# Attention with one product per head that gives values and the sum of the probabilities together

**Trace summary.** How to read it: one execution, slowest core, us unless ns; L and a number is a source line. 1 busy time by engine, 2 the same in 40 slices (tenths; PEclk the granted TensorE clock), 3 DMA queues, 4 the chain that set the end, 5 groups by cost and what they waited for, 6 DMA issues and landing times.

```text
span 207.2 us, 5302 instructions; the slowest of 8 cores (204.4 to 207.2 us)
## 1 busy us (share of the span) xinstructions
PE 189.4 (91%) x2094; PEld 148.8 (72%) x2094; DVE 129.3 (62%) x373; ACT 92.8 (45%) x248; POOL 81.4 (39%) x110
## 2 busy tenths in 40 slices
PE   7499779999999999999999999899999889999880
PEld 2257534578789999999998776745686656978770
DVE  0348657834688685444845862696665395786874
ACT  2057431187454667555465334311627204727320
POOL 8324671325127947989767421010001010114271
PEclk9759999999999999999999999999999999999998
DMA  5915447026100210070022000332002200000001
GB/s 103 264 65 164 136 122 219 33 74 172 51 2 3 67 73 3 4 280 5 2 70 85 0 3 3 104 127 78 5 5 83 77 3 3 3 0 5 0 0 51
DMA packets 10248, 13.20 MB, mean 64 GB/s; under 512 B 1584, under 2 KB 7664, under 8 KB 10224
## 3 DMA queue, kind: packets, MB, share of 16 engines
q1 hardware_dynamic: 10224, 12.87, 20.5%
HBM read 7.78 MB, written 0.26 MB: 39 GB/s over the span
## 4 chain that ended last, share of the span: by engine, by line
PE 69%; DVE 14%; DMA 6%; issue 3%; ACT 3%; POOL 2%; SPq 2%; DVEq 0%; POOLq 0%; ACTq 0%
PE pair L731 10%; PE pair L425 7%; PE pair L575 6%; PE pair L427 6%; PE pair L426 6%; PE pair L586 5%; PE pair L589 4%; PE pair L752 4%; PE pair L538 3%; DMA plain<-in_plain 3%; DVE row_max L1045 2%; PE pair L672 2%; PE pair L571 2%; PE pair L433 2%; DVE xT L1051 2%
## 5 line engine op out<-in xcount | busy, mean ns | idle before, releaser
L919 POOL TENSOR_TENSOR work<-work 128x256 f32<-128x256 f32 (+1 forms) x56 | 41.1, 735 | 35.7 <-DVE work L1140 21.3
L425 PE MATMUL pair<-xT_hi,w_lo 128*128 128x256 f32 (+1 forms) x116 | 37.2, 321 | 0.6 <-DVE work L1140 0.5
L834 ACT ACTIVATE work<-pair 128x256 f32<-128x256 f32 (+1 forms) x58 | 22.2, 382 | 33.2 <-PE pair L427 32.8
L1140 DVE SCALAR_TENSOR_TENSOR work<-work,pair 128x256 f32<-128x256 f32 (+1 forms) x58 | 23.5, 416 | 19.0 <-ACT work L835 18.9
L427 PE MATMUL pair<-xT_lo,w_hi 128*128 128x256 f32 (+1 forms) x116 | 32.6, 281 | 0.0
L426 PE MATMUL pair<-xT_hi,w_hi 128*128 128x256 f32 (+1 forms) x116 | 32.5, 280 | 0.0
L877 POOL TENSOR_TENSOR rstd<-var,half 128x2 f32<-128x2 f32 x12 | 8.3, 690 | 61.6 <-DVE var L968 61.6
L1045 DVE TENSOR_REDUCE row_max<-pair 128x8 f32<-128x1024 f32 x24 | 28.5, 1219 | 6.2 <-PE pair L538 6.0
L752 PE MATMUL pair<-busy 128*128 128x512 bf16 x90 | 28.1, 410 | 1.3 <-POOL half L871 1.3
L813 ACT ACTIVATE work<-pair 128x1024 f32<-128x1024 f32 (+1 forms) x30 | 25.0, 851 | 7.3 <-PE pair L575 7.0
L731 PE MATMUL pair<-plain,work 128*128 128x128 f32 (+1 forms) x192 | 27.5, 275 | 0.0
(11 more groups left out here) (139 smaller groups left out, 275.4 us busy)
## 6 DMA issues: line engine op xcount, KB each, us to landing
raw<-in_split SPq DMA_DIRECT2D x8, 352.0 KB, 4.0
k_stack<-parts SPq DMA_DIRECT2D x18, 128.0 KB, 2.2
q_stack<-parts SPq DMA_DIRECT2D x18, 128.0 KB, 2.1
plain<-in_plain SPq DMA_DIRECT2D x3, 384.0 KB, 3.4
plain<-in_plain SPq DMA_DIRECT2D x2, 320.0 KB, 5.4
raw<-in_split SPq DMA_DIRECT2D x2, 320.0 KB, 3.8
plain<-in_plain SPq DMA_DIRECT2D x2, 256.0 KB, 4.2
plain<-in_plain SPq DMA_DIRECT2D x1, 392.0 KB, 3.5
```

The source lines that it names most:

```text
L425: mm(out, wl, hi, start=True, stop=False)
L919: po.tensor_tensor(g.hidden_of(s, u)[0:n, :], g.gate[0:n, i, :], g.up[0:n, i, :], ALU.mult).then_inc(s.hid.sem, 1)
L1140: stt(g.gate[0:rows, u % DEEP, :], g.gate[0:rows, u % DEEP, :], 1.0, g.GATE[u % 2][0:rows, :], ALU.add, ALU.mult).then_inc(s.silu.sem, 1)
```

**Starting point.**

| | before |
|---|---|
| median of 3 runs | 209.81 us (209.2 to 216.38) |
| the profiled execution: time, span of its slowest core | 209.04 us, 207.2 us |
| spans of the cores | 204.4 to 207.2 us |
| mean granted TensorE clock of the cores | 0.981 to 0.995 |
| busy TensorE (matmul), VectorE | 189.4 us (91%), 129.3 us (62%) |
| busy ScalarE, GpSimd | 92.8 us (45%), 81.4 us (39%) |
| chain that ended last, by engine | TensorE 69%, VectorE 14%, DMA 6%, issue 3%, ScalarE 3% |
| in that chain, sums L586 and values L589 | 5% and 4% |
| L586 sums, busy | 384 records, 19.7 us |
| L589 values, busy | 384 records, 19.3 us |
| L752 dummy products, busy | 90 records, 28.1 us |

**Computes.**

```python
def _L1_xattn_ref(x, contenoised_img, Wq, Wk, Wv, Wo):
    q = x @ Wq
    k = contenoised_img @ Wk
    v = contenoised_img @ Wv
    ... # split into 16 heads of 8 channels
    scores = jnp.einsum('bhqd,bhkd->bhqk', q, k) * scale
    weights = jax.nn.softmax(scores, axis=-1)
    out = jnp.einsum('bhqk,bhkd->bhqd', weights, v)
    out = out.transpose(0, 2, 1, 3).reshape(B, SQ, E)
    return out @ Wo

x = _layernorm(x + _L0_attn_ref(...))     # linear attention
x = _layernorm(x + _L0_xattn_ref(...))    # softmax, 16 heads
x = _layernorm(x + _L0_ffn_ref(...))      # shared + 7 experts, top 1
x = _layernorm(x + _L1_attn_ref(...))     # softmax in a window of 64, 16 heads
x = _layernorm(x + _L1_xattn_ref(...))    # softmax, 16 heads
x = _layernorm(x + _L1_ffn_ref(...))      # shared + 8 experts, top 2
```

**Patch.** The stationary matrix of ones goes away. A head's eight value columns in `v_pad` are followed by a column of ones (column 8 of its 16), so that one product gives the values and the sum, the sum in the row below the values. Two heads share 32 output rows, so one pack now covers 16 rows a head and the output of a sequence has 256 columns instead of 128 for the values and 128 for the sums. On VectorE a block transpose (32x32) brings query onto the partitions and each head's sum beside its values; a reciprocal of 16 sums a partition, a product, and a second block transpose that also restores the order of the channels follow. The ones are set by GpSimd at the start, after the zeros. The values are written into `v_pad` by two operations instead of four. The order strings of SP, TensorE, ScalarE, GpSimd and VectorE are new; TensorE's has 118 dummy products instead of 90. Only TensorE's is shown.

```diff
@@ -45,7 +45,7 @@
     + [(f"{a}_{w}", C) for a in ("A1", "X1") for w in ("k", "v", "q", "o")]
     + [("F1_down", 5 * C)])
 CONST, CONST_COLS = _ranges(
-    [("ident", 128), ("sum", NJ * SLOT), ("first", 8),
+    [("ident", 128), ("first", 8),
      ("A0_bqkv", 3 * C), ("A0_bout", C), ("X0_bv", C), ("X0_bo", C), ("F0_brouter", 8),
      ("X0_bq", 1), ("X0_bk", 1), ("A0_bv", 1), ("one", 1)])
 LATE = [(PLAIN["A1_k"][0], PLAIN["A1_o"][1]), (PLAIN["X1_k"][0], PLAIN["X1_o"][1]), PLAIN["F1_down"]]
@@ -84,22 +84,22 @@
 ORDERS = {
...
     "PE":
-        "2222222222220002102011100010021101011212120202222121222202222022202202102222210212212220012210000000"
-        "0001210011121101100010011200000211000000000001000011100100100000111100010000000110000010001001100010"
-        "1011100101010111000001001100111111111101100111011111111111111110111100110111100110000010110000001000"
-        "2022120222110122221110110110111101110100211202100102100000002122002222112122222222222101120000011111"
-        "1111110011000000101111110111011111010111",
+        "2222222202222222000120101001200111010112112202202221222122022222202202202210222201212221220012222200"
+        "0100000002112200221111111022100010100000110000000000000100001000101001101100000011100010000000110101"
+        "0101010100010010101100000000111100011111111110110111011101111111111111101110011101111010011020002210"
+        "1100100000200220102221102122222121022110022211111111101222102001122210220122210000000002212200222122"
+        "12222122222110212200010000111111111100101000010111111110111111100111",
...
 }
@@ -223,7 +223,7 @@
                 s.maxT_ps, s.maxT = sig(of + "maxT_ps", SEQS), sig(of + "maxT", SEQS)
                 s.max_in = [sig(of + f"max_in{b}", 16) for b in range(SEQS)]
                 s.t_ps, s.exp = sig(of + "t_ps", len(EXP_UNITS)), sig(of + "exp", len(EXP_UNITS))
-                s.pv, s.rden, s.att = sig(of + "pv", SEQS), sig(of + "rden", SEQS), sig(of + "att", SEQS)
+                s.pv, s.divide, s.att = sig(of + "pv", SEQS), sig(of + "divide", 3 * SEQS), sig(of + "att", SEQS)
                 s.xb = sig(f"xb_{g}") if biased else None
                 output_signals(s, g)
@@ -276,7 +276,8 @@
 
                 s.probs = work[:].rearrange("p (b j g n) -> p b j g n", b=SEQS, j=NJ, g=NG)
                 s.x_in = s.attT[:].rearrange("p b c -> p b c")
-                s.rden = s.xT[:].rearrange("p (i n) -> p i n", i=SEQS)
+                s.ratio = s.xT[:].rearrange("p (i n) -> p i n", i=SEQS)
+                s.rden = mine("rden", [128, SEQS, HEADS])
                 s.gate, s.up, s.hidden = (
                     work[:, i * DEEP * T:(i + 1) * DEEP * T].rearrange("p (i t) -> p i t", i=DEEP) for i in range(3))
                 s.spread = work[:, 12 * T:16 * T].rearrange("p (i t) -> p i t", i=PAIRS1)
@@ -327,8 +328,7 @@
 
             def heads(s, b):
 
-                to = s.pair[1][:, 1 - b, 0:2 * N]
-                return to[:, 0:N], to[:, N:2 * N]
+                return s.pair[1][:, 1 - b, 0:2 * N], s.pair[1][:, 1 - b, 2 * N:4 * N]
 
         groups = [Group(g) for g in range(GROUPS)]
         block = ctx.enter_context(nc.Block())
@@ -363,7 +363,7 @@
 
             def softmax(g, s):
 
-                sp.wait_ge(pad_fills, 3 * g.g + 3)
+                sp.wait_ge(pad_fills, 4 * g.g + 4)
                 sp.wait_ge(s.k_hi.sem, s.k_hi.at(1))
                 sp.dma_start(g.k_stack[0::4].bitcast(f32), g.k_hi.bitcast(f32)).then_inc(s.k_in.sem, 16)
                 sp.dma_start(g.k_stack[2::4].bitcast(f32), g.k_hi.bitcast(f32)).then_inc(s.k_in.sem, 16)
@@ -580,14 +580,10 @@
                 def probs_v(b, j, exps):
 
                     pe.wait_ge(s.exp.sem, s.exp.at(exps))
-                    num, den = g.heads(b)
-                    a = CONST["sum"][0]
+                    sums = g.heads(b)[0][:, j // 2 * N:(j // 2 + 1) * N]
                     for i in range(NG):
-                        mm(den[SLOT * i:SLOT * (i + 1)], const[:, a + SLOT * j:a + SLOT * (j + 1)], g.probs[:, b, j, i, :],
-                           start=j == 0, stop=j == NJ - 1, skip_group_check=True)
-                    for i in range(NG):
-                        last = mm(num[SLOT * i:SLOT * (i + 1)], g.v_pad[:, b, NJ * i + j, :], g.probs[:, b, j, i, :],
-                                  start=False, stop=j == NJ - 1, skip_group_check=True)
+                        last = mm(sums[SLOT * i:SLOT * (i + 1)], g.v_pad[:, b, NJ * i + j, :], g.probs[:, b, j, i, :],
+                                  start=j == 0, stop=j == NJ - 1, skip_group_check=True)
                     if j == NJ - 1:
                         last.then_inc(s.pv.sem, 1)
@@ -941,6 +937,10 @@
 
             for g in groups:
                 po.memset(g.v_pad[:], 0.0).then_inc(pad_fills, 1)
+                po.wait_ge(pad_fills, 4 * g.g + 1)
+                for i in range(2):
+                    last = po.memset(g.v_pad[:, :, i::2, 2 * D * i + D:2 * D * i + D + 1], 1.0)
+                last.then_inc(pad_fills, 1)
                 po.memset(g.k_stack[:].bitcast(f32), 1.0).then_inc(pad_fills, 1)
                 po.memset(g.q_stack[:].bitcast(f32), 0.0).then_inc(pad_fills, 1)
             po.wait_ge(ld_rest, 32)
@@ -990,14 +990,14 @@
             def values(g, s):
 
                 dv.wait_ge(ld_rest, 32)
-                dv.wait_ge(pad_fills, 3 * g.g + 1)
+                dv.wait_ge(pad_fills, 4 * g.g + 2)
                 dv.wait_ge(s.v_ps.sem, s.v_ps.at(1))
-                for i in range(NG):
-                    to = g.v_pad[:, :, i::NG, D * i:D * (i + 1)]
-                    src = g.VALUES.rearrange("p (b j g d) -> p b j g d", b=SEQS, j=NJ, g=NG)[:, :, :, i]
+                for i in range(2):
+                    to = g.v_pad[:, :, i::2, 2 * D * i:2 * D * i + D]
+                    src = g.VALUES.rearrange("p (b h i d) -> p b h i d", b=SEQS, h=H // 2, i=2)[:, :, :, i]
                     if s.biased:
-                        bv = K("X0_bv").rearrange("p (j g d) -> p j g d", j=NJ, g=NG)[:, :, i].unsqueeze(1)
-                        last = tt(to, src, bv.to_broadcast((128, SEQS, NJ, D)), ALU.add)
+                        bv = K("X0_bv").rearrange("p (h i d) -> p h i d", h=H // 2, i=2)[:, :, i].unsqueeze(1)
+                        last = tt(to, src, bv.to_broadcast((128, SEQS, H // 2, D)), ALU.add)
                     else:
                         last = nc.vector.tensor_copy(to, src)
                 last.then_inc(s.v_sb.sem, 1)
@@ -1047,11 +1047,20 @@
 
                 def normalise(b):
                     dv.wait_ge(s.pv.sem, s.pv.at(b + 1))
-                    num, den = g.heads(b)
-                    nc.vector.reciprocal(g.rden[:, b, :], den).then_inc(s.rden.sem, 1)
-                    yield
-                    dv.wait_ge(s.rden.sem, s.rden.at(b + 1))
-                    tt(g.attT[:, b, :], num, g.rden[:, b, :], ALU.mult).then_inc(s.att.sem, 1)
+                    sums, turned = g.heads(b)
+                    nc.vector.transpose(turned, sums).then_inc(s.divide.sem, 1)
+                    yield
+                    turned = turned.rearrange("p (a i d) -> p a i d", i=2, d=2 * D)
+                    rden = g.rden[:, b, :].rearrange("p (a i) -> p a i", i=2).unsqueeze(3)
+                    dv.wait_ge(s.divide.sem, s.divide.at(3 * b + 1))
+                    nc.vector.reciprocal(rden, turned[:, :, :, D:D + 1]).then_inc(s.divide.sem, 1)
+                    yield
+                    dv.wait_ge(s.divide.sem, s.divide.at(3 * b + 2))
+                    tt(g.ratio[:, b, :].rearrange("p (a i d) -> p a i d", i=2, d=D), turned[:, :, :, 0:D],
+                       rden.to_broadcast((128, 2 * N // 32, 2, D)), ALU.mult).then_inc(s.divide.sem, 1)
+                    yield
+                    dv.wait_ge(s.divide.sem, s.divide.at(3 * b + 3))
+                    nc.vector.transpose(g.attT[:, b, :], g.ratio[:, b, :].rearrange("p (e a d) -> p a e d", e=2, d=2 * D)).then_inc(s.att.sem, 1)
 
                 dv.wait_ge(s.q_hi.sem, s.q_hi.at(1))
                 stt(g.q_lo, g.QUERIES, K("X0_bq") if s.biased else 0.0, g.q_hi.bitcast(f32), ALU.add, ALU.subtract).then_inc(s.q_lo.sem, 1)
@@ -1300,12 +1309,9 @@
         split[f"F0_gate{e + 1}"] = a["L0_ffn_ew1"][e].T
         split[f"F0_up{e + 1}"] = a["L0_ffn_ew3"][e].T
         plain[f"F0_down{e + 1}"] = _chunk_rows(a["L0_ffn_ew2"][e].T)
-    sums = np.zeros((128, NJ, SLOT), np.float32)
-    for j in range(NJ):
-        sums[:, j, D * j:D * (j + 1)] = 1
     bqkv = a["L0_attn_bqkv"]
     const = {
-        "ident": np.eye(128, dtype=np.float32), "sum": sums.reshape(128, -1),
+        "ident": np.eye(128, dtype=np.float32),
         "first": _rows(np.arange(8, 0, -1).astype(np.float32)),
         "A0_bqkv": _rows(bqkv), "A0_bout": _rows(a["L0_attn_bln"]), "X0_bv": _rows(a["L0_xattn_bv"]),
         "X0_bo": _rows(a["L0_xattn_bo"]), "F0_brouter": _rows(a["L0_ffn_routing_bias"]),
```

(21 more changed lines are left out.)

**Effect.** Run time went up by 0.65%.

| | before | changed |
|---|---|---|
| ratio of the times | 1 | 1.0065, 95% interval 1.0035 to 1.0095 |
| median of 20 runs each | 215.28 us | 210.38 us (208.61 to 211.49) |
| the profiled execution: time, span of its slowest core | 209.04 us, 207.2 us | 209.9 us, 208.0 us |
| spans of the cores in it | 204.4 to 207.2 us | 205.6 to 208.0 us |
| shortest and longest span, mean granted clock at least 0.99 | 204.4 to 205.5 us | 205.6 to 207.1 us |

Thirteen of the twenty runs of before took 213 us and more, as happens when the cores of a die have a lower clock; the ratio leaves such runs out. The change made the kernel slower by 0.65%, where 2.3% faster was forecast. So 10.6 us of products are gone, and nothing is left of it.

A forecast was written before the change was run, and what follows sets the result against it. TensorE, 91% busy, was taken as the bound: 209.8 - 10.6 (sums) + 6.0 (dummy products) + 0.3 (division) - 0.3 (value writes, smaller constant load) = 205.2 us; forecast 205.0 us, 8 times in 10 between 201.5 and 209.5.

The forecast's parts named there:

- A pack of sums costs 0.22 us and 48 of them 10.6 us: TensorE's queue, three attention stages: removing all 48 packs of four 32-row sum products takes out 10.6 us.
- 28 more dummy products cost 6.0 us: TensorE's queue: the new order's 118 dummy products instead of 90, at 0.215 us each, give back 6.0 us.
- The net of the two, -4.6 us: TensorE's queue: 10.6 us of sums removed against 6.0 us of dummy products added, net -4.6 us.
- TensorE 91% busy: Span where the change acts: TensorE 91% busy, the chain of waits mostly on it through the attention stages, so it bounds.
- That dummy products are added was read as a sign of waits: TensorE would otherwise stand still behind exponentials, maxima and transfers, so the added dummy products' 6.0 us were counted in full.
- The division on VectorE costs 1.26 us for a sequence: Between values and output projection: four steps 1.26 us against 1.24 us, plus two handovers, some 0.1 us a sequence; +0.3 us.
- The stated way to the other side: Removed products free nothing, filling time of other waits; slow four-step division adds over 2 us each sequence: 211.5 us.

**Why the prediction was wrong.**

**The main cause.** The change takes 10.9 us of products out of TensorE's queue, and it comes back: measured on a core at full clock, 6.6 us as 28 more dummy products, 3.2 us as time in which TensorE waits, 1.9 us as more time from start to start on the other products and 0.4 us on the packs of values, in all 1.2 us more than before. The time can't simply be left free. With the new products and the order of before (90 dummy products) the cores at full clock take 3.15 us less than before (201.85 us, two cores, against 205.00 us), but on six of eight cores the granted clock falls to 1.2 GHz for 3.4 to 13.7 us at a time between 49 and 187 us, and the kernel takes 212.75 us against 209.52 us. Taking the 28 added dummy products out of the changed kernel's own order put all eight cores at half clock for 6.8 to 17.1 us between 160 and 192 us and raised its ratio to the kernel before from 1.0065 to 1.0249. With the order of before and the freed slots filled again by packs of the same kind, seven of eight cores had no half clock between 40 and 200 us. Shown is thus: in these orders the dummy products are needed once the sums are gone, and they alone take 6.6 of the 10.9 us. Why the new order also waits 3.2 us more was not taken apart.

Not shown is what exactly makes the clock fall. With one dummy product of 256 columns behind each pack of values, in the order of before, packs and dummy products took 26.0 us of one core's queue against 23.5 us for sums and values before, and still seven of eight cores fell to half clock between 43 and 200 us; with two, one core did. The Trainium skill, page "TensorE: Matmul & The Clock Gate", section "HAM oscillation — how this bites in real kernels", tells of a loss of this kind: waits between bursts of products let the clock fall, and the next burst starts at the low one. The traces agree in part. With the new products and the order of before, TensorE was idle on one core for 2.9 of 10.1 us, and the 10.2 us that followed ran at 0.50 of the clock; but an earlier fall on that core came behind ten microseconds with only 0.96 us idle, and another core of the same execution was idle for 2.7 us of ten and kept its clock.

**Step by step.**

- A pack of sums costs 0.22 us and 48 of them 10.6 us: right, 10.9 us were measured.
- 28 more dummy products cost 6.0 us: right, 6.6 us.
- The net of the two, -4.6 us, was taken off the kernel's time in full: this is the step that failed. On the queue it was -4.3 us, and +3.2 us of waiting and +2.3 us on other products stood against it. The mistake lies in having read "TensorE 91% busy" and a chain that stays on TensorE as a queue whose every microsecond is time. With the new products, the order of before, no dummy product added and a full clock, one core got 2.9 us shorter for the 10.9 us taken out, and stood still 5.6 us more (17.1 against 11.5 us). It waited 3.4 instead of 0.9 us for the divided values in front of the output projection, and 2.3 instead of 0.7 us for the transfers that copy the queries; the rest is a longer time from start to start on the products that stayed.
- That dummy products are added was read as a sign of waits. It was one, but of a second thing as well, which the sum had no term for: the clock. In the profile of before each core was at full clock from 15.1 us on until its last stage, after 201 us. The sums had a part in that: without them, and with the same 90 dummy products, six of eight cores fell.
- The division on VectorE costs 1.26 us for a sequence and 0.3 us more than before in all: the first was right, 1.30 us were measured, and nothing speaks against the second. From first start to last end a division took 1.43 us against 1.28 us, and the means of twelve are 1.47 and 1.48 us. With the division replaced by one copy the changed kernel got 1.5 us faster in the medians and 2.2 us on cores at full clock, for some 12 us of VectorE's work. The four steps, block transposes of 0.45 and 0.31 us among them, are not what went wrong. The Trainium skill, page "VectorE: DVE Perf Modes", section "The three transpose paths", has 311 ns for a 128x128 transpose on VectorE in bf16; this case's trace agrees with 310 ns, in f32.
- The stated way to the other side had a first half that comes close (the sums and the dummy products fill time in which other waits run, so that removing them frees nothing; 2.9 of 10.9 us came free at full clock) and a wrong second (over 2 us more of division in each sequence). It had no term for the clock either, so that its nearness is in part luck. Its 211.5 us lie nearer to the measured 210.38 us than the forecast 205.0 us.

The new order cannot be told from the products in one number: with the old products it takes 217.48 us, with the new ones 210.38 us, and the old order takes 209.52 and 212.75 us. So each order is the better one for its own products. Which of the order's other moves cost the 2.8 us that the stretches from 97.3 to 156.5 us lost to those of before (98.6 to 155.0 us) was not tried one by one; the last of them, which has 11 dummy products more, is 1.6 us longer.

**What to carry to other kernels.**

Before an engine's removed work is counted as saved, see what holds the stages where it stood: take the work out with the order unchanged, or do what stays in its place twice, and look at one core at full clock. On TensorE look at a second account too, every core's granted clock: work that is removed may have helped to keep the clock up, and what takes its place costs time again, here 6.6 of 10.9 us. This kernel, with 90 dummy products in it, was close to that edge. Whether a saving on TensorE is worth more there once the chain through the other engines and the transfers is shorter was not tried.

**What the runs showed of the hardware.**

- Alternating packs that use 32 output rows each (four side by side) with products over all 128 is dear: a pack and two dummy products of 256 columns took 0.68 us from one pack to the next, a pack and one 0.57 us, two packs 0.44 us. The second dummy product thus adds 0.11 us, as half of one of 512 columns would at 0.215 us, and the first 0.35 us over the 0.22 us of a pack, so that some 0.24 us, an estimate from these numbers, fall to the change there and back. The Trainium skill, page "TensorEngine Tiling (Array Packing)", section "Key Properties", says that a change of the tiling mode drains TensorE. The trace fits that, but doesn't show how much of the 0.24 us is the drain.
- A block transpose of 128x256 f32 from PSUM to PSUM took 0.446 us, hardly more than an add of that size (0.428 us), and a reciprocal of 16 elements a partition 0.255 us, against 0.954 us for 128.
- Half clock comes in stretches of 3.4 to 20.5 us, at different places on cores that run the same program. With the old order and the new products the fastest core of one execution took 201.7 us and the slowest 210.3 us, so the time of eight cores follows the unluckiest clock.
